# A one-core pre-norm attention and FFN layer in fp32: one transpose for the row maxima, earlier second queries and first weights, a table for the weight steps, shorter norm chains

## The chip, the core and the metric

The kernel runs on one NeuronCore of a Trainium2 chip. The metric is the device time of one launch in microseconds (us). Several runs of the kernel before were timed, and one further execution was profiled. TensorE is called PE, its weight loads PEld, VectorE DVE, ScalarE ACT, GpSimd POOL and SyncE, which issues the DMAs, SP.

## What is computed

One transformer layer over `x` of 4096 tokens by 256 channels, all in fp32:

```python
x = x + attn(layernorm(x))
x = x + ffn(layernorm(x))
# attn: 16 heads of width 16; queries from all 4096 tokens
q = x @ q_w.T + q_b
xd = conv1d(x, conv_w, stride=2, padding=1, depthwise) + conv_b   # 2048 tokens
k = xd @ k_w.T + k_b;  v = xd @ v_w.T + v_b
out = softmax(q k^T / 4) v;  out @ out_w.T + out_b
# ffn: bitlinear rounds a weight row to {-1, 0, 1} times its mean magnitude
h = bitlinear(x, w_fc) + gate * (x @ v.T @ fast_b.T @ u.T)
bitlinear(relu(h) ** 2, w_proj)                                   # 256 -> 1024 -> 256
```

## The kernel before

It is written by hand, engine by engine, with semaphores (`e.wait_ge`); each engine runs its own list in order. Numbers of blocks and steps are those of the code.

**Prologue.** `x` is loaded in four slices of 1024 tokens. For a slice, DVE takes statistics (`layer_norm_stats`), POOL turns the variance into `rstd` and `shift` (`norm`, four small operations), POOL and ACT normalise half of the tokens each, and PE transposes them. From the result come the convolved rows, the keys and the values. Scores of the first block for the row maxima (`max_scores`) are woven in between.

**The loop.** There are 32 blocks `b` (8 chunks of 512 queries times 4 groups of 4 heads) of 16 steps `kt` each, one step for 128 keys. A step of PE is: four score tiles (`score_tile`, L458), whose exponentials ACT writes to a ring (L1017); the four products of the step before with the values, cut in two pieces (`times_v`, L477); and two units of the row maxima of the *next* block (`max_scores`, L437: a unit is two matmuls into one of two double banks `wide`, which DVE reduces with L740). `goal` says how many units are done by which step. PE may write a `wide` bank again only when DVE has reduced it.

**The maxima.** At `kt` 11 DVE combines the maxima (`combine_max`) and POOL splits them in a rounded part and a rest (`split_max`, tile `mparts`). At `kt` 13 PE transposes the four query tiles of `mparts` one after the other (`place_max`, L448), ACT copies the 128x512 bank to `mrows` (L1005), and SP copies from there, by four DMAs (L1420), two rows for each head below the queries of the next block; a row of the keys holds -1, so that the maximum is subtracted within the score product. The first score of the next block waits for these four DMAs (`s_mrows`).

**Work woven into steps.** `query_at` names the steps in which the queries of a further pair of blocks are made: PE L415, ACT rounds (L987), DVE takes the rest (L730), SP stores both parts. `segments` names steps for other work. In blocks 0 to 3 that is the preparation of the FFN weights, 24 segments: 0 makes the low-rank product `low`; 1 starts the first two rows of `w_fc`; 2 to 9 are `w1` for the eight row tiles, for which DVE takes the scale (L765 and three tiny ones), POOL makes them ternary in six operations, and PE turns them (L501, L502); 10 to 23 do the same for `w_proj` in two halves, where DVE's scale is over 1024 columns (segments 11 and 18). From block 4 on, segments are the tail of the chunk before: `project` (PE L541; on DVE L814, then the statistics L686 and L690), the norm, the FFN. In the code of a step an engine does its queries first and its segments after them, and PE the second piece of `times_v` last.

**The end.** After the last step the tail of chunk 7 has the machine to itself: last sums, projection, norm, `x2` transposed, `widen` (L563: weight and activation are each split in a high and a low part, three products), squares, `narrow` (L571), scale (L837), the add of the residual on POOL (L1364), store.

A PE bank is chosen by `BankTable`, which lends the one used longest ago out of three (banks 0, 1, 3).

## Time and profile before

| | |
|---|---|
| median of 3 runs (lowest, highest) | 1665.85 us (1664.29, 1671.82) |
| the profiled execution, its own time | 1670.33 us |
| its span, first to last instruction | 1668.5 us |
| mean granted TensorE clock | 0.988 of full speed |
| PE busy | 1623.0 us (97%), 13526 matmuls |
| DVE busy | 1356.4 us (81%) |
| ACT busy | 1256.6 us (75%) |
| POOL busy | 403.2 us (24%) |
| chain that ended last | PE 93%, ACT 2%, issue 2%, DVE 2%, POOL 1% |

Busy shares are means over the whole span; matmuls overlap in the pipeline and their ends are modelled, so that PE's share alone does not say how close PE is to its limit. The granted clock is the share of 2.4 GHz: 1.00 is that level, 0.50 is 1.2 GHz.

### The profile page before, as it was taken

The page shows a single profiled execution, that of the slowest core. Times are in us where ns is not written, and L with a number is a line of the kernel's source. Part 1 is how long each engine was busy: PE and PEld are TensorE (multiplying, and loading weights), DVE is VectorE, ACT ScalarE, POOL GpSimd, SP SyncE. Part 2 cuts the span into 40 slices and gives each one's busy share as a digit, 9 for nine tenths or more (in the row PEclk, how much of TensorE's full clock was granted, in tenths as well). Part 3 has the DMA queues.
Part 4 walks back from the last instruction along what each step waited for, and adds up shares of the span by engine and source line. Part 5 has one row for each costly group of instructions (what it writes and reads, how often), then busy time and mean ns, then how long its engine had stood idle before and what let it go on. Part 6 is the DMA issues. An engine that isn't in the chain of part 4 may idle for free.

```text
span 1668.5 us, 36387 instructions
## 1 busy us (share of the span) xinstructions
PE 1623.0 (97%) x13526; PEld 706.8 (42%) x13526; DVE 1356.4 (81%) x1391; ACT 1256.6 (75%) x2325; POOL 403.2 (24%) x526
## 2 busy tenths in 40 slices
PE   5999999999999999999999999999999999999996
PEld 3544333444434453344434443344434444344425
DVE  7777788987899779987899779987899778997704
ACT  5546677877687778877787778877787777877792
POOL 7435133025002320025002320025001330025001
PEclk9978999999999999999999999999999999999999
DMA  6621121201001010100001010100102010100000
GB/s 180 117 58 39 64 58 52 46 2 17 18 2 33 2 27 8 33 2 13 21 2 33 2 27 8 33 2 11 24 2 33 2 27 8 33 2 1 15 14 13
DMA packets 32589, 45.32 MB, mean 27 GB/s; under 512 B 4340, under 2 KB 19076, under 8 KB 32404
## 3 DMA queue, kind: packets, MB, share of 16 engines
q1 hardware_dynamic: 32416, 43.00, 11.4%
q8 instruction: 110, 1.80, 0.5%
q14 instruction: 63, 0.52, 0.1%
HBM read 27.68 MB, written 14.68 MB: 25 GB/s over the span
## 4 chain that ended last, share of the span: by engine, by line
PE 93%; ACT 2%; issue 2%; DVE 2%; POOL 1%; DMA 0%; POOLq 0%; ACTq 0%; DVEq 0%
PE bank L477 33%; PE bank L458 27%; PE wide L437 12%; PE bank L563 5%; PE bank L571 3%; PE bank L415 2%; ACT ring L1017 2%; PE bank L541 2%; PE bank L448 1%; PE bank L486 1%; PE bank L527 1%; PE bank L403 1%; DVE maxes L740 1%; PE wide L563 1%; PE bank L384 0%
## 5 line engine op out<-in xcount | busy, mean ns | idle before, releaser
L740 DVE TENSOR_REDUCE maxes<-wide 128x2 f32<-128x1024 f32 x1024 | 1235.1, 1224 | 163.4 <-PE wide L437 162.6
L1017 ACT ACTIVATE ring<-bank 128x512 f32<-128x512 f32 x2010 | 1085.0, 597 | 262.4 <-PE bank L458 166.7
L437 PE MATMUL wide<-keys,queries 48*128 48x512 f32 x2048 | 742.6, 451 | 5.5 <-DVE maxes L740 5.3
L458 PE MATMUL bank<-queries,keys 50*128 50x512 f32 x2010 | 736.2, 446 | 2.7 <-ACT ring L1017 0.2
L477 PE MATMUL bank<-ring,values 128*17 128x256 f32 (+1 forms) x7680 | 632.0, 401 | 4.1 <-ACT ring L1017 3.3
L458 PEld LDWEIGHTS bank<-queries,keys 50*128 50x128 f32 x2010 | 305.4, 186 | 449.9 <-ACT ring L1017 320.7
L437 PEld LDWEIGHTS wide<-keys,queries 48*128 48x128 f32 x2048 | 299.9, 186 | 31.8 <-issue 31.2
L477 PEld LDWEIGHTS bank<-ring,values 128*17 128x17 f32 x7680 | 127.4, 95 | 332.4 <-issue 216.3
L1211 POOL TENSOR_SCALAR mparts<-maxs 128x16 fp32r<-128x16 f32 x32 | 7.1, 221 | 462.9 <-DVE maxs L748 462.9
L1289 POOL TENSOR_TENSOR relu<-relu 128x512 f32<-128x512 f32 x56 | 58.4, 1042 | 191.4 <-ACT relu L1072 191.4
L1293 POOL TENSOR_TENSOR hidden<-relu,hidden 128x512 fp32r<-128x512 f32 x56 | 71.9, 1284 | 4.7
L1306 POOL TENSOR_TENSOR x<-x 128x256 f32<-128x256 f32 x28 | 19.9, 730 | 194.4 <-DVE x L831 194.4
L1072 ACT ACTIVATE relu<-bank 128x512 f32<-128x512 f32 x56 | 33.5, 597 | 42.1 <-PE bank L563 42.1
L571 PE MATMUL bank<-w,hidden 128*128 128x256 f32 x480 | 61.4, 283 | 0.2 <-DVE hidden L868 0.2
L571 PEld LDWEIGHTS bank<-w,hidden 128*128 128x128 f32 x480 | 58.1, 188 | 5.9 <-ACT ring L1017 5.1
L1257 POOL TENSOR_TENSOR x<-x,ob_all 128x1024 f32<-128x1024 f32 x8 | 19.0, 2372 | 131.2 <-DMA x<-x 131.2
L831 DVE TENSOR_TENSOR x<-bank,vb_all 128x512 f32<-128x512 f32 x14 | 9.7, 692 | 37.7 <-PE bank L571 37.7
L563 PE MATMUL bank<-xT_hi,w_hi 128*128 128x512 f32 x116 | 38.9, 417 | 0.0
L563 PE MATMUL bank<-xT_hi,w_lo 128*128 128x512 f32 x116 | 36.1, 392 | 0.0
L563 PE MATMUL bank<-xT_lo,w_hi 128*128 128x512 f32 x116 | 35.9, 391 | 0.0
L415 PE MATMUL bank<-xnT,qw 128*128 128x512 f32 x64 | 35.8, 686 | 0.0
L1156 POOL TENSOR_SCALAR rstd<-meanvar 128x2 f32<-128x2 f32 (+1 forms) x20 | 4.9, 246 | 127.7 <-DVE meanvar L690 123.5
(142 smaller groups left out, 892.3 us busy)
## 6 DMA issues: line engine op xcount, KB each, us to landing
queries<-q_parts SPq DMA_DIRECT2D x96, 128.0 KB, 4.1
q_parts<-xT_lo SPq DMA_DIRECT2D x30, 256.0 KB, 2.0
x<-x SPq DMA_DIRECT2D x8, 512.0 KB, 6.2
out<-x SPq DMA_DIRECT2D x16, 256.0 KB, 2.2
keys<-k_parts SPq DMA_DIRECT2D x24, 128.0 KB, 4.6
ring<-x SPq DMA_DIRECT2D x2, 1024.0 KB, 6.2
x_slice<-x SPq DMA_DIRECT2D x2, 1024.0 KB, 10.5
queries<-mrows SPq DMA_DIRECT2D x128, 4.0 KB
```

Of the source, the lines that this page charges most:

```text
L415: ins = e.matmul(bank, qw[:, k, hc * P:(hc + 1) * P], xnT[:, k, 1 + c * CH:1 + (c + 1) * CH], start=(k == 0), stop=(k == KC - 1))
L437: ins = e.matmul(bank[:, half * BANK:(half + 1) * BANK], queries[rows, b % SLOTS, gp, q * P:(q + 1) * P], keys[rows, b % NG * GP + gp, at ...
L458: e.matmul(bank, keys[rows, b % NG * GP + g // 2, kt * P:(kt + 1) * P], queries[rows, b % SLOTS, g // 2, :]).then_inc(s_score, 1)
L477: ins = e.matmul(pv_bank[32 * g:32 * g + VW, cols], values[:, kt, b % NG * G + g, :], probs[(G * step + g) % RING][:, cols], start=(kt == ...
L541: ins = e.matmul(bank[:, j * C:(j + 1) * C], attnT[:, k, q * P:(q + 1) * P], ow[:, k, :], start=(k == 0), stop=(k == KC - 1))
L563: ins = e.matmul(bank, w[:, k, at], xT[:, k, :], start=(n == 0 and k == 0), stop=(n == 2 and k == KC - 1))
L571: ins = e.matmul(bank, hidden[:, j, f, q * P:(q + 1) * P], w2[:, f, :], start=(f == 0 and j == 0), stop=(f == FT - 1 and j == HALVES - 1))
L740: e.tensor_reduce(maxes[:, b % 2, q, 2 * gp:2 * gp + 2, at], wide[n % 2][:, :].rearrange("p (j n) -> p j n", j=2), AX_X, ALU.max) \
L1017: e.activation(probs[n % RING], banks[USE["s", n][0]], ACT.Exp).then_inc(s_exp, 1)
L1072: e.activation(relu[f % 2][:, :], bank, ACT.Relu).then_inc(s_emptied[i], 1)
L1289: e.tensor_tensor(buf, buf, buf, ALU.mult).then_inc(s_hidden, 1)
L1293: e.tensor_tensor(hidden[:, 1, f, :], buf, hidden[:, 0, f, :].bitcast(F32), ALU.subtract) \
```

## The change

1. `mparts` becomes one 128x128 tile: both parts, both head halves and all four query tiles lie in 32 of its columns. `place_max` is one transpose instead of four, ACT copies 32 x 128 instead of 128x512, and each of the four DMAs writes one row of 1024 numbers out of eight source rows of 128.
2. The second pair of queries and weight segment 0 stand ahead of the first step. Queries 2 to 15 each move up by one place. Segments 1 to 23 stand in the steps of `WEIGHT_AT`. The maxima of block 1 are spread over the first twelve steps of block 0 by `share`, one unit in step 0.
3. Norm: DVE adds epsilon to the variance, behind its own statistics; POOL only takes the power. Rows that POOL or DVE normalise are `(x - mean) * rstd`, so that `shift` is left for ACT's rows alone (slices 1 to 3 on POOL, slice 0 on DVE).
4. Last chunk: the first four of the six matmuls of a `widen` wait only for the high part of the transposed rows. The last two of the four residual adds go from POOL to DVE.

```diff
-        mparts = sb("mparts", [P, QT, P])
-        mcols = mparts[:, :, :].rearrange("p t (g w) -> p t g w", g=G)
+        mparts = sb("mparts", [P, P])
+        mcols = mparts[:, 0:HALVES * QT * G].rearrange("p (r j h t) -> p r j h t", r=2, j=HALVES, h=GP)
...
-        WEIGHT_KT = (0, 3, 5, 8, 11, 14)
+        WEIGHT_AT = ((0, 1), (0, 5), (0, 8), (0, 11), (0, 14), (1, 0), (1, 3), (1, 5), (1, 8), (1, 10), (2, 1), (2, 3),
+                     (2, 5), (2, 6), (2, 7), (2, 8), (2, 10), (3, 1), (3, 3), (3, 5), (3, 7), (3, 8), (3, 9))
...
-        query_at = {(p // len(QUERY_KT), QUERY_KT[p % len(QUERY_KT)]): p + 1 for p in range(NB // 2 - 1)}
+        query_at = {(p // len(QUERY_KT), QUERY_KT[p % len(QUERY_KT)]): p + 2 for p in range(NB // 2 - 2)}
+        segments = {at: [(-1, i + 1)] for i, at in enumerate(WEIGHT_AT)}
...
+        share = [PER_STEP + ((0, kt) in query_at or (0, kt) in segments) for kt in range(KT - LEAD)]
+        share[0:2] = [1, PER_STEP]
...
@@ tensor
             def place_max(b):
                 i, bank = lend(("place", b))
                 e.wait_ge(s_mparts, 2 * (b + 1))
-                for q in range(QT):
-                    ins = e.transpose(bank[:, q * P:(q + 1) * P], mparts[:, q, :], ident[:, :])
-                ins.then_inc(s_filled[i], 1)
+                e.transpose(bank[:, 0:P], mparts[:, :], ident[:, :]).then_inc(s_filled[i], 1)
...
                 if c == LAST:
-                    for h in range(2):
-                        emptied(("tx", c, h))
+                    e.wait_ge(s_xT_late, 2)
...
+                    if c == LAST and n == 2:
+                        for h in range(2):
+                            emptied(("tx", c, h))
...
             early = max_scores(early, 2 * before_loop)
+            weights(0)
+            queries_of(1)
             for step in range(STEPS):
@@ vector
                     ins = e.bn_aggr(meanvar[:, t, :], stats[:, t, :])
                 ins.then_inc(s_aggr, 1)
+                e.wait_ge(s_aggr, group + 1)
+                at = slice(t0, t0 + len(tiles))
+                e.tensor_scalar(meanvar[:, at, 1], meanvar[:, at, 1], LN_EPS, None, ALU.add).then_inc(s_var, 1)
...
+            for q in range(HT, QT):
+                i, k = USE["n", LAST, q]
+                e.wait_ge(s_emptied[i], k + 1)
+                e.tensor_tensor(x1[:, q, :], x1[:, q, :], x2[:, q, :], ALU.add).then_inc(s_added_late, 1)
@@ scalar
-                e.copy(mrows[:, :], bank).then_inc(s_emptied[i], 1)
+                e.copy(mrows[0:HALVES * QT * G, 0:P], bank[0:HALVES * QT * G, 0:P]).then_inc(s_emptied[i], 1)
@@ gpsimd
-                e.tensor_scalar(rstd[:, at], meanvar[:, at, 1], LN_EPS, None, ALU.add).then_inc(s_norm, 1)
-                e.wait_ge(s_norm, 4 * group + 1)
-                e.tensor_tensor(rstd[:, at], rstd[:, at], half[:, at], ALU.pow).then_inc(s_norm, 1)
-                e.wait_ge(s_norm, 4 * group + 2)
-                e.tensor_tensor(shift[:, at], meanvar[:, at, 0], rstd[:, at], ALU.mult).then_inc(s_norm, 1)
-                e.wait_ge(s_norm, 4 * group + 3)
-                e.tensor_scalar(shift[:, at], shift[:, at], -1.0, None, ALU.mult).then_inc(s_norm, 1)
+                e.tensor_tensor(rstd[:, at], meanvar[:, at, 1], half[:, at], ALU.pow).then_inc(s_rstd, 1)
@@ sync
-                for g in range(G):
-                    at = ROW_TILE * (g % 2) + SPLIT
-                    e.dma_start(queries_raw[at:at + HALVES, b % SLOTS, g // 2, :], mrows[32 * g:32 * g + HALVES, :]) \
+                for r in range(2):
+                    for j in range(HALVES):
+                        at = ROW_TILE * r + SPLIT + j
+                        n = GP * QT * (HALVES * r + j)
+                        e.dma_start(queries_raw[at:at + 1, b % SLOTS, :, :].rearrange("r h (t n) -> r (h t) n", t=QT),
+                                    mrows[n:n + GP * QT, 0:P]).then_inc(s_mrows, 16)
```

Where instructions move, in the order of the built programs. On PE, at the end of the prologue and the first steps, before:

```order
L403 MATMUL bank<-kv_w,x_slice 128x256 x4
L437 MATMUL wide<-keys,queries 128x512 x4
L458 MATMUL bank<-queries,keys 128x512
L437 MATMUL wide<-keys,queries 128x512
L458 MATMUL bank<-queries,keys 128x512
L437 MATMUL wide<-keys,queries 128x512
L458 MATMUL bank<-queries,keys 128x512
L437 MATMUL wide<-keys,queries 128x512
L458 MATMUL bank<-queries,keys 128x512
L437 MATMUL wide<-keys,queries 128x512 x3
L493 MATMUL bank<-vlr,fbT 16x256
```

And in the changed program, the same place (L408 are the values, L442 the maxima, L461 the scores, L496 `low`, L420 the queries):

```order
L408 MATMUL bank<-kv_w,x_slice 128x256 x4
L442 MATMUL wide<-keys,queries 128x512 x4
L496 MATMUL bank<-vlr,fbT 16x256
L420 MATMUL bank<-xnT,qw 128x512 x2
L461 MATMUL bank<-queries,keys 128x512
L442 MATMUL wide<-keys,queries 128x512
L461 MATMUL bank<-queries,keys 128x512
L442 MATMUL wide<-keys,queries 128x512
L461 MATMUL bank<-queries,keys 128x512 x3
```

`low` and the queries now stand between the last maxima of the prologue and the first score, and step 0 has two matmuls for maxima instead of six. On DVE, in the tail of a chunk within the steps (block 4, `project` of both halves), before:

```order
L814 TENSOR_TENSOR x<-bank,x 128x512
L686 BN_STATS stats<-x 128x6 x2
L690 BN_AGGR meanvar<-stats 128x2 x2
L814 TENSOR_TENSOR x<-bank,x 128x512
L686 BN_STATS stats<-x 128x6 x2
L690 BN_AGGR meanvar<-stats 128x2 x2
L740 TENSOR_REDUCE maxes<-wide 128x2 x10
```

And in the changed program:

```order
L824 TENSOR_TENSOR x<-bank,x 128x512
L693 BN_STATS stats<-x 128x6 x2
L697 BN_AGGR meanvar<-stats 128x2 x2
L701 TENSOR_SCALAR meanvar<-meanvar 128x2
L824 TENSOR_TENSOR x<-bank,x 128x512
L693 BN_STATS stats<-x 128x6 x2
L697 BN_AGGR meanvar<-stats 128x2 x2
L701 TENSOR_SCALAR meanvar<-meanvar 128x2
L750 TENSOR_REDUCE maxes<-wide 128x2 x10
```

Two small operations of DVE, each behind its statistics, stand ahead of the next reduction of maxima.

## Rows read from the trace of the kernel before

**Rows 1.** Busy us (x instructions) of each engine by stretch; PEclk is the granted clock.

```profile
93.71:103.95 10.24, 10.14 (x27) 3.04 (x26) 6.67 (x7) 3.98 (x8) 0.00 (x0) 0.50 0.01 2
...
117.60:131.26 13.66, 13.66 (x64) 4.54 (x64) 6.46 (x6) 5.11 (x10) 8.62 (x11) 0.50 0.04 11
...
464.17:504.60 40.43, 40.35 (x378) 14.89 (x380) 39.23 (x36) 35.49 (x66) 0.45 (x2) 1.00 0.06 13
```

**Rows 2.** Timeline of PE in block 7: start, us, what, count.

```profile
494.01 0.49 PE L458 MATMUL bank<-queries,keys 50*128 50x512 f32 x1
...
495.22 0.49 PE L458 MATMUL bank<-queries,keys 50*128 50x512 f32 x1
...
495.88 0.66 PE L448 MATMUL bank<-ident,mparts 128*128 128x128 f32 x4
...
497.02 0.49 PE L458 MATMUL bank<-queries,keys 50*128 50x512 f32 x1
...
501.87 0.49 PE L458 MATMUL bank<-queries,keys 50*128 50x512 f32 x1
```

**Rows 3.** Timeline of the prologue, a run of DVE's reductions.

```profile
33.82 4.61 DVE L740 TENSOR_REDUCE maxes<-wide 128x2 f32<-128x1024 f32 x4
```

**Rows 4.** Timeline of ACT and DVE at the same place as rows 2.

```profile
496.72 0.59 ACT L1005 COPY mrows<-bank 128x512 f32<-128x512 f32 x1
...
497.82 1.23 DVE L740 TENSOR_REDUCE maxes<-wide 128x2 f32<-128x1024 f32 x1 [0.57 <-PE wide L437]
```

**Rows 5.** All transposes of L448: duration ns, lowest, median, highest.

```profile
L448 PE MATMUL bank<-ident,mparts x128: 272/273/444, 84.4 to 1584.6; 128*128 128x128 f32 x128
```

**Rows 6.** Timeline of SP's queue behind rows 4.

```profile
497.34 2.38 SPq L1420 DMA_DIRECT2D queries<-mrows  x4
```

**Rows 7.** DMA issues of the page: count, KB each, median us to landing.

```profile
q_parts<-xT_lo SPq DMA_DIRECT2D x30, 256.0 KB, 2.0
```

**Rows 8.** The chain that ended last, in the prologue: start, us, what.

```profile
9.86 0.52 POOL rstd L1156
...
12.20 0.21 POOL shift L1160
...
12.85 1.10 POOL ring L1171 x2
```

**Rows 9.** The same chain at the start of block 0.

```profile
91.03 2.37 DVE maxes L740 x2
...
98.72 3.71 PE bank L415 x4
...
110.97 1.92 PE bank L415 x4
```

**Rows 10.** Timeline of PE at step 5, the first weight tile.

```profile
116.21 0.46 PE L501 MATMUL bank<-ident,prep 128*128 128x128 f32 x2 [0.90 <-ACT ring L1017]
```

**Rows 11.** The chain at the end of block 1, segment 11.

```profile
212.99 1.22 DVE wstats L765
...
214.23 0.17 DVE wstats L767
...
214.66 1.02 issue
```

**Rows 12.** Timeline of DVE behind the statistics of a chunk, block 8.

```profile
525.97 11.91 DVE L740 TENSOR_REDUCE maxes<-wide 128x2 f32<-128x1024 f32 x10
```

**Rows 13.** The chain in the tail of the last chunk.

```profile
1636.85 0.35 POOL rstd L1156
...
1638.08 0.21 POOL shift L1160
...
1638.62 0.75 DVE x L851 x2
...
1640.83 0.70 DVE xT_lo L858
...
1665.21 0.68 POOL x L1364
```

More of the change, by code:

```diff
@@ L250, in build_layer @@
                     *sel_uses[1], *turns[3], *key_uses[2], *sel_uses[2], *key_uses[3], *sel_uses[3],
-                    *value_uses[0], *value_uses[1], *value_uses[2], ("place", 0), *value_uses[3]]
+                    *value_uses[0], *value_uses[1], *value_uses[2], ("place", 0), *value_uses[3], ("low",), ("q", 1)]
         for key in prologue:
@@ L1170, in normalise_slice @@
                     tokens, col = xs[s][:, t, :], s * ST + t
[L1171 removed]
+                    e.tensor_scalar(tokens, tokens, meanvar[:, col, 0:1], rstd[:, col:col + 1], ALU.subtract, ALU.mult) \
                         .then_inc(s_xn_pool, 1)
@@ L1360, in gpsimd @@
                 norm_of_chunk(LAST, h)
-            for q in range(QT):
+            for q in range(HT):
                 i, k = USE["n", LAST, q]
```

69 lines of the change are left out of this document (42 added, 27 removed).

## The prediction

> **What bounds the kernel now.** I read the page first: PE is busy 97% and stands for 93% of the chain that ended last, DVE is second with 81%. Such shares are means, so the next view is the busy time by stretch. Block 7, which has no woven work, takes 40.43 us, in which PE shows 40.35, DVE 39.23 and ACT 35.49 [rows 1]: two engines could be the bound. Which one it is the timeline tells. An ordinary half step, from one first score to the next, is 495.22 - 494.01 = 1.21 us; the half step that holds the four transposes is 497.02 - 495.22 = 1.80 [rows 2], and behind it DVE stood idle for 0.57 us, waiting for PE [rows 4]. Four reductions of maxima in a row take 4.61 us [rows 3] and one takes 1.23 [rows 4], so DVE can start one every (4.61 - 1.23) / 3 = 1.13 us, below PE's 1.21. So PE sets the pace of an ordinary step, with DVE 0.08 us per half step behind it. What is taken from PE comes off the time; what is added to DVE costs nothing only where it is not already late.
>
> Two stretches at the start of the loop are different: in 93.71 to 103.95 and in 117.60 to 131.26 the granted clock is 0.50, the 1.2 GHz level [rows 1], and there PE is busy all the time. The first lies behind a piece of the chain in which PE waited for DVE's reductions (2.37 us [rows 9]), the second behind a wait of PE of 0.90 us ahead of the first weight tile [rows 10].
>
> **The change, part by part.** All terms are made against the profiled execution, 1670.3 us.
>
> *One transpose.* Four cost PE 1.80 - 1.21 = 0.59 us [rows 2]. A lone one lasts 0.27 us from start to end [rows 5]; if none of that overlaps, 0.59 - 0.27 = 0.32 is saved. If all four cost the same, three quarters go, 0.44. In between: the four last 0.66 together [rows 2], so three further ones cost (0.66 - 0.27) / 3 = 0.13 each, 0.39 together. I take 0.37. The saving is whole, because DVE waits for PE there [rows 4]. Blocks 1 to 31: 31 x 0.37 = 11.5 us; the one in the prologue stands on the chain too, 0.4. ACT's copy gets shorter than 0.59 us [rows 4], off the path: 0. POOL's split stays two small operations, covered by two steps (without them 0.4 a block).
>
> *The four row DMAs.* They stay four and 4 KB each. They are issued from 497.34 to 499.72 [rows 6]; the last issue starts at about 499.1, and if it lands after the 2.0 us of the store of queries [rows 7], that is 501.1, against the first score of the next block at 501.87 [rows 2]. So 0.7 us are spare, and the shorter copy gives 0.3 more. Cost 0; without the cover, a wait in each block. The Trainium skill ("DMA: Bandwidth & Descriptors", Rules for kernel authors) says that the slowest dimension of the access patterns sets how many of the 16 DMA engines share a transfer; by it a copy with eight source rows is spread wider than one with two, and the sum stays the same.
>
> *Norm chain of slice 0.* The chain has POOL's epsilon (0.52 from 9.86), the power, then product and sign (12.85 - 12.20 = 0.65) and the normalisation [rows 8]. Epsilon moves to DVE, at about the 0.17 of a tiny operation there [rows 11]; product and sign leave POOL's way. Gain 0.52 + 0.65 - 0.17 = 1.0 us. DVE's new `shift` waits for the power with the next statistics queued behind it, but these wait for a load that comes later anyway.
>
> *Low and second queries ahead of step 0.* PE makes them while DVE catches up with the last maxima, which PE waited for (2.37 us [rows 9]). But DVE now has `low` and the query's rest in front of its next reduction, and the third score of step 0 needs the bank of these queries, which comes free after an operation of 128x512 on ACT (0.59 for such a one [rows 4]) and one on DVE (0.70 [rows 13]), 1.3 us. Between nothing and 2.4, I take 0.6. More comes from the clock: at 1.2 GHz the queries took 3.71 us, later 1.92 [rows 9]. If PE does not pause long enough for the clock to fall, 1.8. Together 2.4.
>
> *Segment 1 two steps earlier.* The rows of `w_fc` are loaded in the prologue and their scales taken in step 1 rather than 3, so that POOL has finished when PE wants the first tile in step 5. The wait of 0.90 goes [rows 10]. If the clock then stays up, 13.66 us of PE at half speed [rows 1] become 6.8. Between 0.9 and 7.7; I take 7.0, since an execution may have more than one cause for it.
>
> *New meetings on DVE.* Segments 1, 11 and 18 now stand in a step that also has queries. DVE's order is: wait for ACT's rounding, 0.6 [rows 4]; the query's rest, 0.7 [rows 13]; then the scales, 1.7 [rows 11]; then one reduction, 1.13: 4.1 us. PE needs the `wide` bank that this frees after three half steps, 3.6 us. Cost between 0 and, if nothing overlaps, the scales' 1.7; I take 0.35 each, somewhat under the difference, 1.0 in all.
>
> *Segment 11.* At the end of block 1 DVE's scale of 1024 columns holds the chain from 212.99 to the reductions behind 214.66 [rows 11], 1.67 us; PE has a little other work, so 1.4 is lost. In step 1 of block 2 it stands beside queries of 1.92 us of PE [rows 9]. Gain 1.4.
>
> *Epsilon on DVE in the chunks.* Behind the statistics of a chunk DVE is late: the ten reductions take (11.91 - 1.23) / 9 = 1.19 each [rows 12], faster than PE's 1.21, which is how a late engine looks. Two operations of 0.17 with the wait between them, 0.2 each, come straight on top: 0.4 x 7 chunks = 2.8, less what is spare. Cost 2.6, bounds 0 and 2.8.
>
> *The end.* In the last norm POOL's epsilon of 0.35 becomes 0.17 on DVE, but the first half's epsilon delays DVE by as much; the product and the sign, 1638.62 - 1638.08 = 0.54, go [rows 13]. The first `widen` no longer waits for the low part, 0.70. The last add on POOL is 0.68 behind three others [rows 13]; with two on DVE behind its scaling the store starts about 0.8 earlier. Together 2.0. The Trainium skill ("GPSIMD Engine Reference", 1. Specifications) says that POOL's SBUF interfaces contend with DVE instructions that have two SBUF inputs. The adds on both engines are of this kind; by it they would partly run one after the other, and the end would give 1.2 to 2.0 instead.
>
> *Sum:* 11.5 + 0.4 + 1.0 + 2.4 + 7.0 - 1.0 + 1.4 - 2.6 + 2.0 = 22.1 us. From 1670.3 that is 1648.2. The median of the runs before lies 4.5 us lower, 1665.85, and 1665.85 - 22.1 = 1643.7. If the executions differ by their time at 1.2 GHz, the median has less of it to give back. I put the median after between the two, a little nearer to the upper: **1646.5 us**.
>
> **The rivals.**
>
> *A. The clock falls as before.* At the start of the loop PE still pauses: for the bank of the second queries, or for DVE in steps 2 and 3. For it speaks that before a pause of 0.90 us was followed by 13.66 us at 1.2 GHz [rows 1, 10] and that the change adds pauses of this size. Against it, that step 5 loses its pause and the stretch ahead of step 0 gets 2.4 us of PE work. Then 1.8 and 6.1 of the gain are gone: 22.1 - 7.9 = 14.2, so 1656.1 from the own time, 1651.7 from the median; 1654. The Trainium skill ("TensorE: Matmul & The Clock Gate", The HAM clock gate) says that the throttled clock is the default and that sustained activity releases it. By that rule each new pause is a risk, as in this rival.
>
> *B. The transposes were free.* If the time of a block were DVE's, with PE catching up, 11.5 us stay away: 10.6 gained, 1657.5. Against it the 0.57 us of idle DVE [rows 4].
>
> *C. More than forecast.* 0.44 for each block, the low part of the new costs, nothing lost on the clock: 2.2 + 2.6 + 1.0 more, about 1641.
>
> *D. Slower: the row copies land late.* One row of 4 KB in one partition, gathered from eight, is a shape that the trace does not have. The spare time is 0.7 + 0.3. If the last of the four lands 1.7 us later than now, each of 31 blocks waits 0.7 us and the gain is gone; at 2.5 us later it is 1.5 a block, 46 us, so 1646.5 + 46 = 1693. For it: four issues in a row on one queue multiply any growth of an issue by four; from 0.6 us each [rows 6] it takes 1.0. Against it: the bytes are the same, and stores of 256 KB land in 2.0 [rows 7].
>
> **How the numbers follow.** The forecast 0.60, A 0.22, B 0.06, C 0.08, D 0.04. 0.5% is 8.3 us, about what this measurement tells from no change: faster means below 1657.5. The forecast and C lie below it, A for the most part (0.17), B for half: 0.88. Within: 0.05 of A and 0.03 of B, 0.08. Slower: D, 0.04. The range reaches down to C, 1640, and up over A, 1656; outside remain B, D and the ends of the others, some 0.15.
>
> **What would show each step right or wrong.** The step with the one transpose: about 1.43 us for its half step, against 1.80, and DVE's idle time behind it near 0.2. The granted clock between 90 and 135 us: 1.00 in most of it, or A. No wait of PE ahead of the first weight tile. No DVE stall at the end of block 1. Seven waits of PE for DVE's maxima, 0.4 us each, in the two steps after the statistics of a chunk: if there are none, the cost of epsilon was wrong. First transposes of the prologue near 13.1 rather than 14.1 us. From the last exponential to the end 2 us less. The forecast falls if PE waits for the row copies at the first score of a block, or if the place step shrinks by less than 0.3.

## The result

| | median us | runs | ratio to before |
|---|---|---|---|
| before | 1668.48 | 1664.29 to 1671.82 (4) | 1 |
| changed | 1655.55 | 1654.92 to 1656.37 (4) | 0.9932, 95% [0.9909, 0.9955] |

The change makes the kernel faster by 0.68%. (The ratio is worked out from the single runs; the quotient of the two medians would be 0.9923, because the runs of before fall in two groups, as the first experiment shows.) The forecast had the sign right and the size wrong: 22.1 us were forecast from the profiled execution of before (1670.33), and the profiled execution after took 1654.92, which is 15.4 less. 1655.55 lies at the upper end of the range.

**The transposes.** Timeline of PE, ACT, SP and DVE of the changed kernel, at the place that rows 2, 4 and 6 show for before (L461 is L458 of before, L452 is L448, L750 is L740); all from block 7.

```profile
487.61 0.49 PE L461 MATMUL bank<-queries,keys 50*128 50x512 f32 x1
...
488.27 0.33 PE L452 MATMUL bank<-ident,mparts 128*128 128x128 f32 x1
...
489.09 0.50 PE L461 MATMUL bank<-queries,keys 50*128 50x512 f32 x1
...
489.38 2.64 SPq L1441 DMA_DIRECT2D queries<-mrows  x4
...
489.90 2.45 DVE L750 TENSOR_REDUCE maxes<-wide 128x2 f32<-128x1024 f32 x2 [0.26 <-PE wide L442]
...
493.98 0.50 PE L461 MATMUL bank<-queries,keys 50*128 50x512 f32 x1
```

The half step takes 489.09 - 487.61 = 1.48 us instead of 1.80 [rows 2], and DVE's idle time behind it falls from 0.57 [rows 4] to 0.26. The four row DMAs are issued in 2.64 us instead of 2.38 [rows 6], and the first score of the next block, at 493.98, does not wait for them. In this profile it waits in no block; in some of the kernels below it does once. From the first exponential of one step to that of the next, the step with the transpose took 3.03 us before and takes 2.70 in every block that has one.

**The clock.** Windows of the changed kernel; columns as in rows 1.

```profile
98.27:101.69 3.42, 3.42 (x7) 1.46 (x6) 2.19 (x2) 1.57 (x4) 0.00 (x0) 0.50 0.02 5
118.75:122.17 3.42, 3.42 (x24) 0.81 (x20) 2.03 (x3) 2.12 (x4) 3.10 (x4) 0.50 0.14 43
454.20:494.54 40.34, 40.24 (x375) 14.67 (x374) 39.40 (x36) 35.13 (x67) 0.44 (x2) 1.00 0.01 2
```

The two long stretches at the 1.2 GHz level [rows 1] have become two of 3.42 us. That looks like the forecast coming true; the second profile of before, below, says otherwise.

**The norm chain.** The chain that ended last, in the prologue of the changed kernel (start, us, what; POOL's L1190 is L1171 of before).

```profile
10.17 1.67 POOL rstd L1176
...
11.94 4.85 POOL ring L1190 x4
...
16.92 1.94 PE bank L378 x8
18.86 2.24 PE bank L420 x4
```

And POOL's groups of the prologue (output and inputs, shapes, count, busy us, mean ns of one):

```profile
L1190 POOL TENSOR_SCALAR ring<-ring,meanvar,rstd 128x256 f32<-128x256 f32 x8 | 10.0, 1260 | 0.1
L1190 POOL TENSOR_SCALAR x_slice<-x_slice,meanvar,rstd 128x256 f32<-128x256 f32 x8 | 9.9, 1255 | 0.0
```

One tile takes 1.2 us; before, two took 1.10 [rows 8]. The shorter chain did work as far as it goes: POOL starts its first tile at 11.94 instead of 12.85 [rows 8], 0.91 us earlier. But four tiles now hold the chain for 4.85 us. The first transposes start at 14.52, not at 13.1 as forecast, and PE's first queries behind them at 18.66, where the profile of before has 17.53. The forecast had taken the new operation to cost what the old one did.

**The start of the loop.** Timeline of PE and DVE of the changed kernel, from the queries ahead of step 0 to step 3 (L420 makes queries, L775 is the weights' row scale, L765 of before).

```profile
92.71 1.98 PE L420 MATMUL bank<-xnT,qw 128*128 128x512 f32 x4
...
96.25 0.73 PE L461 MATMUL bank<-queries,keys 50*128 50x512 f32 x3 [0.90 <-DVE xT_lo L740]
...
103.80 0.41 DVE L775 TENSOR_REDUCE wstats<-prep 128x1 f32<-128x256 f32 x1
...
105.33 7.02 DVE L750 TENSOR_REDUCE maxes<-wide 128x2 f32<-128x1024 f32 x6
106.69 0.51 PE L442 MATMUL wide<-keys,queries 48*128 48x512 f32 x2 [0.46 <-DVE maxes L750]
```

PE waits 0.90 us for the bank of the second queries. In step 1 the scales stand behind the query's rest: DVE comes to its reductions at 105.33, runs six in a row, which is how a late engine looks, and PE waits. The first weight tile, at 116.20, no longer waits.

**The chunks and the end.** DVE behind the statistics in block 8, and the chain in the tail (rows 12 and 13 of before).

```profile
516.48 0.17 DVE L701 TENSOR_SCALAR meanvar<-meanvar 128x2 f32<-128x2 f32 x1
...
518.36 0.17 DVE L701 TENSOR_SCALAR meanvar<-meanvar 128x2 f32<-128x2 f32 x1
518.44 11.95 DVE L750 TENSOR_REDUCE maxes<-wide 128x2 f32<-128x1024 f32 x10
```

```profile
1624.78 0.75 POOL rstd L1176
1625.55 0.75 DVE x L861 x2
...
1627.83 4.38 PE wide L568 x12
...
1649.15 0.84 DVE x L940
```

Between POOL's power and DVE's normalisation no product and sign stand any more; `widen` follows without the low part of 0.70 [rows 13]; the last add is DVE's.

### The profile page after: what moved, and what is told of

Same layout as the page of the kernel before. It is cut to its first block, busy times and chain, and to the rows that moved or that the text cites. A ratio compares the mean times of both kernels' runs of the same rounds, so it can differ in the third digit from the quotient of the medians.

```text
span 1653.1 us, 36170 instructions
## 1 busy us (share of the span) xinstructions
PE 1608.2 (97%) x13430; PEld 697.9 (42%) x13430; DVE 1360.7 (82%) x1414; ACT 1245.8 (75%) x2325; POOL 416.9 (25%) x470
## 4 chain that ended last, share of the span: by engine, by line
PE 91%; DVE 3%; ACT 3%; issue 2%; POOL 1%; DMA 0%; ACTq 0%; DVEq 0%; POOLq 0%
PE bank L480 33%; PE bank L461 27%; PE wide L442 12%; PE bank L568 5%; PE bank L576 4%; PE bank L420 2%; ACT ring L1036 2%; PE bank L544 2%; DVE maxes L750 1%; PE bank L489 1%; PE bank L408 1%; PE bank L530 1%; PE wide L568 1%; PE bank L400 1%; PE bank L452 1%
## 5 line engine op out<-in xcount | busy, mean ns | idle before, releaser
L750 DVE TENSOR_REDUCE maxes<-wide 128x2 f32<-128x1024 f32 x1024 | 1235.2, 1224 | 149.9 <-PE wide L442 149.0
L442 PE MATMUL wide<-keys,queries 48*128 48x512 f32 x2048 | 740.4, 450 | 4.7 <-DVE maxes L750 4.6
L461 PE MATMUL bank<-queries,keys 50*128 50x512 f32 x2010 | 735.7, 446 | 5.1 <-DVE xT_lo L740 0.9
L461 PEld LDWEIGHTS bank<-queries,keys 50*128 50x128 f32 x2010 | 306.3, 185 | 450.7 <-ACT ring L1036 319.4
L442 PEld LDWEIGHTS wide<-keys,queries 48*128 48x128 f32 x2048 | 300.6, 185 | 32.8 <-issue 32.1
L1176 POOL TENSOR_TENSOR rstd<-meanvar,half 128x2 f32<-128x2 f32 (+1 forms) x20 | 19.0, 952 | 127.4 <-DVE meanvar L701 123.3
L1310 POOL TENSOR_SCALAR hidden<-relu 128x512 fp32r<-128x512 f32 x56 | 34.6, 618 | 4.9
```

The costliest lines, as they stand in the source:

```text
L442: ins = e.matmul(bank[:, half * BANK:(half + 1) * BANK], queries[rows, b % SLOTS, gp, q * P:(q + 1) * P], keys[rows, b % NG * GP + gp, at ...
L461: e.matmul(bank, keys[rows, b % NG * GP + g // 2, kt * P:(kt + 1) * P], queries[rows, b % SLOTS, g // 2, :]).then_inc(s_score, 1)
L750: e.tensor_reduce(maxes[:, b % 2, q, 2 * gp:2 * gp + 2, at], wide[n % 2][:, :].rearrange("p (j n) -> p j n", j=2), AX_X, ALU.max) \
L1310: e.tensor_scalar(hidden[:, 0, f, :], buf, 1.0, 1.0, ALU.mult, ALU.mult).then_inc(s_hidden, 1)
```

## The experiments

Thirteen kernels were run. The table sums up twelve of them (the thirteenth, forms, measures one operation) and the two kernels of the case by place: the start of the first exponential, the length of blocks 0 to 3 and of blocks 4 to 31, the time from the last exponential to the end, the span, and how many us of the first 170 ran at the 1.2 GHz level. All times are differences of starts of exponentials in the timelines, worked out for each kernel. They are one profile each: where a stretch at 1.2 GHz fell in a place, that place is longer, the time up to the first exponential too. "Step 8" is the sum of the seven steps (kt 8 of blocks 4, 8, ... 28) behind the statistics of a chunk.

| kernel | first exp | b 0 | b 1 | b 2 | b 3 | b 4-31 | end | span | 1.2 GHz | step 8 |
|---|---|---|---|---|---|---|---|---|---|---|
| before, first profile | 91.72 | 67.39 | 56.11 | 50.94 | 48.26 | 1311.35 | 42.76 | 1668.5 | 30.7 | 17.65 |
| before_again | 92.60 | 61.16 | 55.06 | 50.93 | 48.21 | 1311.50 | 42.44 | 1661.9 | 13.7 | 17.74 |
| one_transpose | 92.67 | 60.14 | 54.77 | 50.67 | 47.89 | 1302.82 | 43.47 | 1652.4 | 10.2 | 17.67 |
| transpose_and_end | 92.23 | 60.04 | 54.75 | 50.63 | 47.89 | 1303.23 | 40.33 | 1649.1 | 10.2 | 17.76 |
| changed | 95.31 | 60.07 | 54.77 | 50.18 | 46.87 | 1306.16 | 39.77 | 1653.1 | 10.2 | 20.42 |
| queries_in_loop | 93.11 | 60.46 | 54.73 | 50.14 | 49.08 | 1305.65 | 40.36 | 1653.5 | 10.2 | 20.40 |
| pool_mult_add | 92.88 | 58.78 | 55.82 | 50.17 | 46.91 | 1307.26 | 41.25 | 1653.1 | 6.8 | 21.67 |
| segment1_late | 96.46 | 57.60 | 54.77 | 50.17 | 46.86 | 1306.58 | 40.92 | 1653.4 | 6.8 | 20.44 |
| epsilon_on_pool | 96.62 | 58.62 | 54.77 | 50.19 | 46.86 | 1303.69 | 40.40 | 1651.2 | 10.2 | 17.76 |
| even_share | 96.27 | 59.48 | 54.77 | 50.16 | 46.89 | 1307.21 | 41.18 | 1656.0 | 10.2 | 20.44 |
| best1 | 92.64 | 60.00 | 54.76 | 50.15 | 45.89 | 1303.65 | 39.95 | 1647.0 | 6.8 | 17.72 |
| best2 | 93.40 | 59.91 | 55.83 | 50.19 | 45.93 | 1303.46 | 40.55 | 1649.3 | 13.7 | 17.70 |
| best3 | 90.85 | 60.99 | 55.83 | 50.18 | 48.15 | 1303.37 | 41.15 | 1650.5 | 13.7 | 17.75 |
| best4 | 93.16 | 57.63 | 54.76 | 50.18 | 45.99 | 1303.70 | 41.05 | 1646.5 | 3.4 | 17.75 |

**1. The kernel before, profiled again.** No edit.

> The kernel before, unchanged, for a second profile of it. Its times fall in two groups, near 1662.5 us and near 1671 (profiled: 1670.33). Theory: the two groups differ only by the stretches at 1.2 GHz between 90 and 135 us, 23.9 us long in the first profile; a profile of the lower group shows about 7 us there, its first four blocks some 8 us shorter, and every later block as in the first profile. Rival: the groups differ by something spread over the whole loop. If this run falls in the upper group too, it tells only how well two profiles agree.

1663.69 us, a profile of the lower group. Its page of the cores, its windows, and PE ahead of the first weight tile:

```profile
core 0: 1661.9 us, clock 0.993
```

```profile
96.40:103.22 6.82, 6.70 (x15) 2.25 (x14) 4.28 (x5) 2.18 (x4) 0.00 (x0) 0.50 0.01 2
117.60:131.26 13.66, 13.43 (x108) 5.59 (x108) 10.54 (x15) 8.37 (x16) 9.56 (x12) 1.00 0.18 56
```

```profile
116.27 0.46 PE L501 MATMUL bank<-ident,prep 128*128 128x128 f32 x2 [0.91 <-ACT ring L1017]
```

The wait of 0.91 us ahead of the first weight tile is there, as in [rows 10], and the stretch behind it runs at 1.00. So that pause alone does not bring the 13.66 us at 1.2 GHz of [rows 1]. The start of block 4 comes at 308.0 instead of 314.4, and blocks 4 to 31 agree within 0.2 us of 1311: the two profiles differ at the start alone. Over all measurements 16 of 49 executions of before took 1668.8 to 1672.3 us (mean granted clock 0.987 to 0.989), 33 took 1661.5 to 1666.4 (0.992 to 0.995), median 1663.5. Of 51 executions of the nine kernels with the one transpose that were run more than once, one (best2, 1657.4) lies more than 5 us above its kernel's median; 12 of the 51 are of the two kernels that are as before up to the tail but for the transposes, and none of these does. So the upper group goes with the three transposes; by what mechanism, the runs do not show.

**2. One transpose alone.** The kernel before with these lines and the layout that goes with them:

```diff
-                for q in range(QT):
-                    ins = e.transpose(bank[:, q * P:(q + 1) * P], mparts[:, q, :], ident[:, :])
-                ins.then_inc(s_filled[i], 1)
+                e.transpose(bank[:, 0:P], mparts[:, :], ident[:, :]).then_inc(s_filled[i], 1)
```

> The kernel before with nothing but the one transpose (layout of the columns, split, copy and row DMAs as in the changed kernel). Theory: the place step shrinks by 0.33 us in every block as in the changed kernel, 32 x 0.33 = 10.6 us, ratio 0.9937 against before, and that is most of what the whole change gained. Rival: the place step shrinks but the time comes back in the next steps, where DVE (1.13 us a half step against PE's 1.21) has become the later one: less than 6 us, ratio above 0.996.

1653.41 us, ratio 0.9925 [0.9900, 0.9950]: as much as the whole change. Against the second profile of before, blocks 4 to 31 are 1311.50 - 1302.82 = 8.7 us shorter, 28 x 0.33 = 9.2 less 0.57 that came back in one step, the last of block 9. There PE waited for the row copies before the first score of block 10:

```profile
586.31 2.64 SPq L1420 DMA_DIRECT2D queries<-mrows  x4
...
591.48 0.50 PE L456 MATMUL bank<-queries,keys 50*128 50x512 f32 x1 [0.49 <-DMA queries<-mrows]
```

The rival is refuted: the time does not come back in DVE's steps behind. But the row copies have little time to spare. PE waits for them once in five of the kernels run here (0.49 us in this one, 0.86 in pool_mult_add, 0.8 in even_share, 0.71 in best4, 0.2 in best1), and never in the two profiles of before or in that of the changed kernel.

**3. The forms of POOL's normalisation.** Slices 1 to 3 use four forms in turn; three of them leave the right normalisation out.

```diff
+                    elif t == 2:
+                        e.tensor_scalar(tokens, tokens, shift[:, col:col + 1], rstd[:, col:col + 1], ALU.subtract, ALU.mult)
+                    elif t == 4:
+                        e.tensor_scalar(tokens, tokens, shift[:, col:col + 1], rstd[:, col:col + 1], ALU.add, ALU.mult)
+                    else:
+                        e.tensor_scalar(tokens, tokens, rstd[:, col:col + 1], meanvar[:, col, 0:1], ALU.mult, ALU.add)
```

> The changed kernel, with four forms of POOL's normalisation of a 128x256 tile in slices 1 to 3 (slice 0 stays as it is): subtract and mult with the mean read out of the pairs (mean, variance); subtract and mult with both scalars from dense rows (the shift stands for the mean); add and mult with dense scalars; mult and add with the mean out of the pairs as the second scalar. The last three leave the right normalisation out of the result. Theory 1, the pair of operations decides (mult first, then add, is fast; anything else is slow): 1.22, 1.22, 1.22 and 0.55 us. Theory 2, the place of the scalar decides: 1.22, 0.55, 0.55 and 1.22 us. Theory 3, subtract alone is slow: 1.22, 1.22, 0.55 and 0.55 us. Theory 4, the tiles or DVE's traffic decide: all four alike.

POOL's groups in the prologue of this kernel; L1193 is the form of the change, L1196 subtract and mult with dense scalars, L1199 add and mult, L1202 mult and add with the mean out of the pairs:

```profile
L1193 POOL TENSOR_SCALAR ring<-ring,meanvar,rstd 128x256 f32<-128x256 f32 x5 | 6.1, 1227 | 0.2
...
L1196 POOL TENSOR_SCALAR ring<-ring,shift,rstd 128x256 f32<-128x256 f32 x1 | 1.2, 1223 | 0.0
L1202 POOL TENSOR_SCALAR x_slice<-x_slice,rstd,meanvar 128x256 f32<-128x256 f32 x2 | 1.1, 558 | 0.0
L1199 POOL TENSOR_SCALAR x_slice<-x_slice,shift,rstd 128x256 f32<-128x256 f32 x2 | 1.1, 556 | 0.0
```

Theory 3: it is the subtract alone. Neither the order (add first is fast) nor the place of the scalar matters.

**4. POOL by mult and add again.** The changed kernel with

```diff
-                    e.tensor_scalar(tokens, tokens, meanvar[:, col, 0:1], rstd[:, col:col + 1], ALU.subtract, ALU.mult)
+                    e.tensor_scalar(tokens, tokens, rstd[:, col:col + 1], shift[:, col:col + 1], ALU.mult, ALU.add)
```

> The changed kernel with POOL's normalisation in the prologue and in the chunks as x times rstd plus shift again; the shift of slice 0 still comes from DVE, that of a chunk's rows from two tiny operations on POOL. Theory: the slow form cost the start of the kernel; the four tiles of slice 0 take 2.2 us instead of 4.85, PE starts on them up to 0.7 earlier and no longer waits for each, less 0.3 for the wait for DVE's shift: the first exponential comes 2.3 us earlier, ratio 0.9918 against before, where the changed kernel has 0.9932. Rival: the prologue is bound by the loads and by later slices, so that only POOL's busy time falls: the first exponential within 0.5 us, ratio 0.9932.

The first exponential comes at 92.88, 2.43 us earlier, as the theory said, but half of that is the clock: the changed kernel had a fall at 84.62 to 88.03, just ahead of the loop, and this one has none so early. The norm chain by itself is seen at a place ahead of which the clock fell in none of them, PE's first product of the values out of `x_slice`. The changed kernel, this one, and the second profile of before:

```profile
77.07 1.99 PE L408 MATMUL bank<-kv_w,x_slice 128*128 128x256 f32 x8
```

```profile
75.86 1.99 PE L408 MATMUL bank<-kv_w,x_slice 128*128 128x256 f32 x8
```

```profile
75.59 1.99 PE L403 MATMUL bank<-kv_w,x_slice 128*128 128x256 f32 x8
```

So mult and add give back 1.2 us, and even then the shorter chain gains nothing on before (75.95 in its first profile). Why shows in the chain that ended last in before_again: it goes through the load of the second slice and its statistics on DVE, not through POOL's norm of slice 0.

```profile
5.78 7.69 DMA ring<-x
...
13.49 2.73 DVE stats L686 x8
```

The whole was 1655.77 us, 0.9937 [0.9913, 0.9961], which is no gain. Part of that is a new cost in the chunks: the seven steps 8 grow from 20.42 to 21.67, 0.18 us each. The product and the sign on POOL are not what costs, for best1 has them too, with epsilon on POOL, and its steps 8 take 17.72, as before. What grew is DVE's second epsilon of a chunk, from 0.17 to between 0.37 and 0.41 us in each of the seven (the last section shows one). Part is where the clock fell: block 0 is 1.29 us shorter, but block 1 has a fall in its step 0 (1.05 longer) and the tail 3.4 us more of it, and takes 1.5 longer. PE also waited 0.86 us for the row copies once. A gain of 1 to 2 us is no more than what one or two such stretches move, and no total of five rounds shows it.

**5. Queries inside the loop again.**

```diff
-        query_at = {(p // len(QUERY_KT), QUERY_KT[p % len(QUERY_KT)]): p + 2 for p in range(NB // 2 - 2)}
+        query_at = {(p // len(QUERY_KT), QUERY_KT[p % len(QUERY_KT)]): p + 1 for p in range(NB // 2 - 1)}
+        segments[0, 0] = [(-1, 0)]
-            weights(0)
-            queries_of(1)
             for step in range(STEPS):
```

> The changed kernel with the low-rank tile and the second queries back in steps 0 and 1 of the loop (pairs of queries one place later again, as before); segment 1 stays early. Theory: the move ahead of the loop is worth what was forecast, 2.4 us, of which 1.8 by the clock: ratio 0.9946 against before. Rival 1: it is the move ahead of the loop, and not segment 1, that kept the clock up; then 90 to 135 us show again some 17 us at 0.50 or more and the loss is 6 us, ratio 0.997. Rival 2: the move was worth nothing, as its place ahead of the loop costs what it saves in the loop: ratio 0.9932.

1655.84 us, 0.9937 [0.9914, 0.9960]. Block 4 starts at 307.52 against 307.20 in the changed kernel, with the same 10.2 us at 1.2 GHz, though not at the same places: the move is worth 0.3 us, too little to tell from nothing (forms, with the queries ahead as well, starts block 4 at 306.24). The queries (1.98 us) and the low tile stand ahead of the loop, and what they cost there is what step 0, step 1 and a step of block 3 lose. Rival 2 holds, rival 1 does not: without the move there is no more low clock than with it.

**6. Segment 1 back in step 3.**

```diff
-        WEIGHT_AT = ((0, 1), (0, 5), (0, 8), (0, 11), (0, 14), (1, 0), (1, 3), (1, 5), (1, 8), (1, 10), (2, 1), (2, 3),
+        WEIGHT_AT = ((0, 3), (0, 5), (0, 8), (0, 11), (0, 14), (1, 0), (1, 3), (1, 5), (1, 8), (1, 10), (2, 1), (2, 3),
```

> The changed kernel with segment 1 (the scales of the first weight rows) back in step 3 of block 0; the rows are still loaded in the prologue, the shares are the same. The second profile of the kernel before has the wait of PE of 0.91 us ahead of the first weight tile and no fall of the clock behind it. Theory: the early segment 1 was worth nothing: the wait comes back in step 5 and the late maxima of step 3 (3.38 us) go; steps 3 to 5 together, 3.38 + 4.36 + 4.99 = 12.73 us in the changed kernel, stay within 0.4. Rival, as forecast: they get longer by 0.5 or more, or the clock falls for 10 us or more behind the wait.

A further line of the edit names the steps of `share`, so that the shares stay as they were. 1655.18 us, one run. Steps 3 to 5 take 2.43 + 4.34 + 5.04 = 11.81 us instead of 12.73: shorter by 0.92, which neither theory had. DVE and PE of this kernel:

```profile
109.93 0.41 DVE L775 TENSOR_REDUCE wstats<-prep 128x1 f32<-128x256 f32 x1
...
115.84 0.49 PE L442 MATMUL wide<-keys,queries 48*128 48x512 f32 x2 [0.34 <-DVE maxes L750]
116.39 0.46 PE L504 MATMUL bank<-ident,prep 128*128 128x128 f32 x2
```

The tile starts at 116.39, in the changed kernel at 116.20. With the third unit of maxima in step 5, PE has work until the weights are ready, and the wait of 0.9 stays away even with the late segment. So beside these shares the early segment 1 bought nothing and cost 0.9 in step 3. Without the third unit the wait is real: even_share, below, has the early segment and takes 4.09 in step 5, where before_again takes 5.06, and pays for it in step 3 with 3.20 against 2.43, so that 0.2 is left.

**7. Epsilon on POOL in the chunks.**

```diff
+                if NSC <= group < norm_group(LAST, 0):
+                    e.wait_ge(s_aggr, group + 1)
+                    e.tensor_scalar(meanvar[:, at, 1], meanvar[:, at, 1], LN_EPS, None, ALU.add).then_inc(s_var, 1)
```

> The changed kernel with epsilon added on POOL again for the seven chunks inside the loop (prologue and last chunk as they are). Theory: the two tiny operations on DVE cost PE 0.38 us a chunk in the step after the statistics; that step goes from 2.91 to 2.53 us, 7 times, 2.7 us in all. Rival: the slow normalisation on POOL delays something as well, or takes DVE's turn at the memory: the step stays above 2.7.

The seven steps 8 together: 17.76 instead of 20.42, 2.7 us, as said. The slow normalisation, still in this kernel (34 us of POOL in the chunks instead of 15), costs nothing there. 1652.94 us, one run.

**8. Even shares.**

```diff
-        share = [PER_STEP + ((0, kt) in query_at or (0, kt) in segments) for kt in range(KT - LEAD)]
-        share[0:2] = [1, PER_STEP]
+        share = [1] * (KT - LEAD)
```

> The changed kernel with the units of maxima of the first block shared evenly over the steps again (1 or 2 a step, no third one beside queries or weights). Theory: a step of block 0 that has three units beside the queries is late by 0.5 to 0.7 us (steps 7 and 10: 5.07 and 5.09 against 4.55 and 4.37 in the kernel with the one transpose alone), and step 0, which now has 2 units instead of 1, gains nothing back: block 0 gets shorter by 1.2 us at the same clock. Rival: the sum of DVE's work is the same, and what is taken from steps 5, 7 and 10 is paid in the others: block 0 within 0.4 us.

1657.78 us, one run. Steps 7 and 10 fall from 5.07 and 5.09 to 4.54 and 4.36, as the theory said, but steps 0 and 1 take 2.94 and 8.01 instead of 2.45 and 6.06. Block 0 is 59.48 against 60.07 in the changed kernel, both with 6.8 us at 1.2 GHz in it, and against 58.62 in epsilon_on_pool, which has the old shares and 3.4 us less of low clock there. 0.6 shorter lies between the theory (1.2) and the rival (0.4), and the low clock stood in other steps, so this run does not decide; best1, with even shares and 6.8 us too, has 60.00. In all kernels a step with a third unit is 0.5 to 0.7 us longer, with or without queries, which speaks for PE's time for one more unit and against a meeting. What the changed shares do buy is a first step with one unit.

**9. The corrected versions.** best1 is the changed kernel with POOL by mult and add, epsilon of the chunks on POOL, even shares, segment 1 in step 2 and segment 18 in step 0 of block 3:

```diff
-        WEIGHT_AT = ((0, 1), (0, 5), (0, 8), (0, 11), (0, 14), (1, 0), (1, 3), (1, 5), (1, 8), (1, 10), (2, 1), (2, 3),
-                     (2, 5), (2, 6), (2, 7), (2, 8), (2, 10), (3, 1), (3, 3), (3, 5), (3, 7), (3, 8), (3, 9))
+        WEIGHT_AT = ((0, 2), (0, 5), (0, 8), (0, 11), (0, 14), (1, 0), (1, 3), (1, 5), (1, 8), (1, 10), (2, 1), (2, 3),
+                     (2, 5), (2, 6), (2, 7), (2, 8), (2, 10), (3, 0), (3, 3), (3, 5), (3, 7), (3, 8), (3, 9))
```

> The changed kernel with what the runs so far speak against undone: POOL normalises by mult and add (shift of slice 0 from DVE), epsilon of the chunks on POOL, even shares, segment 1 in step 2 of block 0 and segment 18 in step 0 of block 3, where no queries are. Theory, the parts add up: against the changed kernel 2.4 at the start, 2.7 in the chunks, 1.2 from the shares, 0.93 twice from the meetings, 8 us together: ratio 0.9884 against before, about 1647.5 us. Rival: time at 1.2 GHz takes half of it back, 1651.5.

1649.77 us, 0.9906 [0.9886, 0.9927]. Block 3 is 0.98 shorter (segment 18), the steps 8 are 2.7 shorter, the first exponential comes 2.7 earlier (again without the fall ahead of the loop; at the place of experiment 4 it is 75.64, 1.4 earlier). Moving segment 1 by one step only moved its cost, and the shares gave nothing: the span is 1647.0 against 1653.1, 6.1 of the 8.

best2 added the negated mean, segment 1 in step 3 and other shares; best3 is best2 with the queries in the loop.

```diff
+        share = [1, 2, 3, 2, 2, 2, 3, 2, 2, 3, 2, 2]
+            e.tensor_scalar(meanvar[:, 0:ST, 0], meanvar[:, 0:ST, 0], -1.0, None, ALU.mult).then_inc(s_minus_mean, 1)
```

> best1 with three differences: slice 0 is normalised on POOL by add and mult with the mean negated by DVE beside the power, so that POOL does not wait for the shift; segment 1 in step 3 of block 0; shares with 1 unit in step 0 and third units in steps 2, 6 and 9, where there are neither queries nor weights. Theory: a third unit costs PE 0.5 to 0.7 us wherever it stands, so only the late maxima at the start of the loop count: 0.3 us from the norm chain and about 1 from step 1, a span of 1645.7 against 1647.0, ratio 0.990 against before. Rival: nothing, as step 1's 8.13 us come from the clock: 1647.0 to 1648.

> best2 with the low-rank tile and the second queries in steps 0 and 1 of the loop again. Theory: where they stand makes no difference, since PE makes them in either place and the wait for their bank only moves: the start of block 4 within 1 us of best2, the ratios within their intervals. Rival: ahead of the loop is better by the 2.4 us that were forecast.

1651.93 us, 0.9928 [0.9908, 0.9949], and 1652.88, 0.9934 [0.9917, 0.9950]. best2 has 13.7 us at 1.2 GHz in its first 170, where best1 has 6.8, so its total says nothing on its three edits. Two places do. Where best1 is at 75.64, best2 and best3, in which POOL does not wait for the shift, are at 75.07 and 75.37. And step 1, without low clock in it, takes 4.58 in best2, against 8.13 in best1 with 6.8 us of it: most of best1's long step was the clock, as the rival said. The pair tells something too: both have 13.7, and block 4 starts at 305.3 and 306.0, 0.7 us for the queries ahead of the loop.

**10. The transpose and the end, and best4.** transpose_and_end is one_transpose with the three edits of the tail (epsilon on DVE and no shift in the last norm, `widen` before the low part, two of the last adds on DVE). best4 is best1 with segment 1 in step 3 and the shares of the changed kernel.

> The kernel before with the one transpose and the three edits of the end (epsilon on DVE and no shift in the last norm, the first weight product before the low part, two of the last adds on DVE), nothing else. Theory: the parts add up and the rest of the change is worth nothing: 10.5 and 2.7 us off the second profile of before (span 1661.9), 1648.7, ratio 0.992 minus 0.0016, 0.9905 or so. Rival: the change's remaining parts do help, by the 5 us that are forecast for them; then this stays 3 us or more behind the changed kernel: 1657 or more.

> best1 with segment 1 in step 3 and the shares of the changed kernel (block 0 of segment1_late, the shortest seen, 57.6 us). Theory, the parts add up: first exponential at 92.7, blocks 0 to 3 at 57.6, 54.8, 50.2 and 45.9, the rest of the loop 1303, the end 39.9: a span of 1644 and a time near 1646, ratio 0.988 against before. Rival: a stretch at 1.2 GHz turns up elsewhere and takes 2 to 4 us back: 1648 to 1650, as best1.

transpose_and_end: 1650.82 us, 0.9914 [0.9893, 0.9935]. The span is 1649.1, 4.0 less than that of the changed kernel, with the parts for the prologue, the queries, the weights and epsilon all left out. best4: 1649.08 us, 0.9899 [0.9876, 0.9922], span 1646.5. It is the fastest run here; its lead over best1 (0.7 us) and over transpose_and_end (1.7) is within the intervals. A span of 1644 was expected; the tail had 6.8 us at 1.2 GHz and took 41.05 instead of 39.9, and the rest of the difference is 0.5 at the first exponential and 0.7 in the loop.

## Why the prediction was right in its sign and wrong in its size

The terms against the second profile of before, read where the clock was the same as far as a kernel allows it. The measured sum is 7.7, and the spans differ by 1661.9 - 1653.1 = 8.8; the changed kernel's profile also has 3.4 us less at 1.2 GHz ahead of the loop and 3.4 less in the tail, which can account for the rest. The medians say the same: 1663.5 of the lower group less 1655.55 is 8.0. Against the first profile they differ by 15.4; the other 6.6 us are what that one execution lost at its start and two thirds of the executions do not.

| term | forecast | measured | read from |
|---|---|---|---|
| one transpose, 31 blocks (and 0.4 in the prologue) | 11.9 | 10.1 | 0.326 a block (3.03 to 2.70) |
| norm chain of slice 0 | 1.0 | -1.3 | first product of the values out of `x_slice`, 77.07 against 75.59 and 75.95 |
| low and second queries ahead | 2.4 | 0.3 | queries_in_loop, start of block 4 |
| segment 1 earlier, with its meeting | 6.7 | -0.9 | segment1_late (0.2 with even shares) |
| meetings of segments 11 and 18 | -0.7 | -1.3 | step (2, 3) 3.03 to 3.36; block 3, best1 |
| segment 11 | 1.4 | 1.4 | step (2, 0) 4.06 to 2.68 |
| epsilon in the chunks | -2.6 | -2.7 | epsilon_on_pool |
| the end | 2.0 | 2.1 | transpose_and_end, 42.44 to 40.33 |

*The step that failed is "Segment 1 two steps earlier", 7.0 us.* It put the 13.66 us at 1.2 GHz down to the pause of 0.90 ahead of them, since one followed the other in the one profile at hand. The second profile has the pause, 0.91, and runs at 1.00 behind it: the fall belongs to the execution and not to the pause alone. The term's small half fell as well: the wait of 0.9 can be covered by a third unit of maxima, and the earlier scales put DVE behind the query's rest and cost about as much (0.95 in step 3). With the 7.0 goes the clock part of the queries, 1.8: the fall at 93.71, 10.24 us long, is 6.82 in the second profile of before and as short in the kernel with the one transpose alone.

*The base.* The prediction stood between the own time and the median and wrote that the median may have less low clock to give back. That was the right thought with too small a weight: the three times shown were 1671.8, 1665.9 and 1664.3, and the profile shown is one of the upper group. Taken from the lower group, 1663.5, with the clock left out, the forecast's own terms (22.1 - 1.8 - 6.1 = 14.2) give 1649.3.

*The norm chain.* The step "Gain 0.52 + 0.65 - 0.17 = 1.0" counted the operations that leave and none for the one that changes. POOL's subtract takes 1.22 us for a tile that mult and add take in 0.56, and 4 x 0.67 = 2.7 us more stand on the chain. What PE lost by it at the place of experiment 4 is 1.1 to 1.5 us. A second thing was wrong: that the chain sets the start. With mult and add (pool_mult_add, best1, best4) that place comes at 75.64 to 76.15, no earlier than before, because the statistics of the second slice, behind its load, begin as late (13.50 and 13.49).

*The transposes.* The mechanism was right in each part: PE's half step, DVE's idle time, nothing lost behind on DVE (0.57 us once in one_transpose, for a row copy). It is 0.33 instead of 0.37 a block: the lone one still costs PE 1.48 - 1.21 = 0.27 us, which is the case that the forecast had as its lower bound, 0.32. (It lasts 328 ns in the median, so a little of it overlaps.) The prologue's 0.4 cannot be told: the first exponential of one_transpose comes at 92.67 against 92.60, but its clock fell at other places of the prologue.

*Meetings on DVE.* The mechanism and the order on DVE were as told, the size was not: 0.9 us for segments 1 and 18 each, 0.33 for segment 11. The bracket went to 1.7, and the value taken was a fifth of it, although the difference that was worked out was 0.5.

*Epsilon and the end* came out as priced: 0.38 us a chunk against 0.4, and 2.1 against 2.0 at the end (40.33 against 42.44, at the same 6.8 us of low clock; the changed kernel's 39.77 has 3.4 us less of it). The adds did not run one after the other: POOL's two, from 1648.30 to 1649.71, take 0.70 each, against 0.69 in before_again, although DVE starts its own at 1649.07. The bound of 1.2 that the Trainium skill ("GPSIMD Engine Reference", 1. Specifications) would give did not come.

*The rivals.* A did not come; the clock did not fall as in the first profile. What it gave, a gain of 14.2 without the clock, is near what was found (1654 against 1655.55), for other reasons. B is refuted by one_transpose. D did not come: the four issues take 2.64 us instead of 2.38, and in the changed kernel every block starts on time. Its mechanism is there all the same, once in an execution of some other kernels and at most 0.86 us. C is refuted with the terms that the table shows to be too large. On the clock the rows speak both ways: a pause of PE of 0.91 us was followed by 1.00 (before_again), the changed kernel's own, 0.90 ahead of 96.25, by 3.42 us at 0.50 from 98.27 on. The Trainium skill ("TensorE: Matmul & The Clock Gate", The HAM clock gate) says that the throttled clock is the default and that activity releases it; by it every pause at the start of the loop is a risk, and these rows do not tell one pause from the other.

## What to carry over

Before a stretch at a low clock is put down to the wait ahead of it, look at a second profile, or at the spread of the times: if they fall in groups as far apart as the term is large, the term is the execution's and not the kernel's, and the sum is to be made from the lower group. When an edit swaps one ALU operation for another on the same data, that is a new price to be bounded, even if the count of instructions falls. A change of eight parts can be one part: the one transpose alone gave 0.9925, the other seven together nothing that could be measured, because what gained (2.1 us at the end, 1.4 from segment 11, 0.3 from the queries: 3.8) stood beside what cost (2.7 for epsilon, 1.3 for two meetings, 0.9 for segment 1, 1.3 in the norm chain: 6.2). And two profiles are compared at a place ahead of which the clock fell in neither: the first exponential here moved by 1.3 us between kernels with the same prologue (95.31 to 96.62), with the stretches at 1.2 GHz.

## What the runs showed of the hardware

POOL's tensor_scalar with subtract as its first operation takes 1223 ns for 128x256 f32 with either layout of the scalar; with mult and add, or add and mult, 556 to 560.

A tiny DVE operation beside POOL's normalisation is slower. Timeline of DVE in block 4 of pool_mult_add, where POOL is at its tiles from 328.18 on:

```profile
326.47 0.17 DVE L701 TENSOR_SCALAR meanvar<-meanvar 128x2 f32<-128x2 f32 x1
...
328.35 0.41 DVE L701 TENSOR_SCALAR meanvar<-meanvar 128x2 f32<-128x2 f32 x1
```

The same operation takes 0.17 us with POOL idle and 0.37 to 0.41 with POOL in mult and add, in all seven chunks; in the changed kernel, where POOL subtracts at the same time, it takes 0.17. That POOL's access to memory is what holds DVE up was not tested by itself.

A lone PE transpose of 128x128 f32 takes 328 ns in the median, one in a group of four 273.

The same program, on one core, has two groups of times 7.6 us apart (medians 1663.5 and 1671.1), and the two profiles of it differ by 6.5 us up to block 4 and by 0.2 behind it. What starts it was not found. The Trainium skill ("TensorE: Matmul & The Clock Gate", Part 4: PE-mode transpose) says that transposes do not count as activity of TensorE as other matmuls do; the upper group is gone where three of four transposes are, which agrees, but the transposes were not replaced by other matmuls of the same length, so it is not shown.
